# Raw position products one tile earlier in each slot of an attention pipeline, and the maximum copied ahead of the exponentials

## The chip, the cores and the metric

The kernel runs on one core of a Trainium2 chip. The metric is the device time of one execution in microseconds (us). Engines are named as the profile names them: PE is TensorE (PEld its weight loads), DVE is VectorE, ACT is ScalarE, POOL is GpSimd, SP is SyncE, which here only issues DMAs.

## What is computed

The reference is an attention block with relative positions, a layer norm, a mixture of experts and a second layer norm. The change lies in the attention, which takes the first 590 us or so of the execution. Two batches of 1024 tokens, 16 heads of width 8:

```
scores = einsum('bhqd,bhkd->bhqk', Q, K) * scale
c2p = take_along_axis(einsum('bhqd,shd->bhqs', Q, pos_key) * scale, rel_pos)
p2c = take_along_axis(einsum('bhkd,shd->bhks', K, pos_query) * scale, p2c_pos)
scores = scores + c2p + swapaxes(p2c, -1, -2)
probs = softmax(scores, axis=-1)
ctx = einsum('bhqk,bhkd->bhqd', probs, V)
```

`rel_pos` is clipped to 128 positions, so only scores near the diagonal (three blocks of 128 keys for a block of 128 queries) need their own position terms.

## The kernel before

One pair of batch and head is a unit; there are 32 units. The attention runs in slots, one for each unit and a few around them, and a slot has eight steps t = 0 to 7, one for each block of 128 queries. Every engine has its own program, written out in full; only semaphores tie them together, and each engine works in the order in which its program is written. In slot s, several units are in work at once:

- **Natural tiles** (`natural`, L689 to L706), unit s: PE forms the scores of 128 queries by 1024 keys in one of two PSUM buffers `nat` and adds the near position terms from `pskew`. A tile may start when DVE has read the tile two before it.
- **DVE**, unit s, for each tile: a custom add with maximum from `nat` and `skew` into `near` (L910) and a maximum over the far scores (L914). Behind tiles 0 to 3 it also adds the row maximum to two tiles of `near` of unit s-1 (L925, two instructions at a step, table `SUB_AT`). At step 6 it finishes unit s-2 (L884, L888, L891). Behind tile 7 comes what this document calls the **maximum chain**: L929 (maximum), L933 and L935 (its split in two bf16 parts `mparts`, which release PE), L939 (`m_hat`).
- **The maximum's transpose** (L753, step `MT_AT` = 1), unit s-1: PE transposes `mparts` into the PSUM buffer `misc`; ACT copies it to `mrow` (L834) and sends it by its own DMA (L836) into rows of `qst`.
- **Transposed scores** (L728, L735): two half tiles at each step into the two PSUM buffers `tps`, five steps behind; ACT takes their exponentials (L827) into `probs`. A half tile waits for the exponential of the one two before it.
- **Product with the values** (L771) at steps 1, 3, 5 and 7; ACT copies the sum out at step 5 (L844), and PE transposes it at step 6 into `misc` (L786).
- **Raw position products** (L806), unit s+2, in four groups r = 0 to 3 (0 and 1 of kind 0, 2 and 3 of kind 1): PE writes each into `misc` at the step that the table `RAW_AT` gives, and ACT copies it to `raw` (L853). Since all four use `misc`, each waits for the copy of the one before it, and group 0 waits for the copy of the maximum.
- **POOL**, unit s+2, for each kind: eight small `tensor_scalar` into `fix` (L654) and one large `tensor_tensor` (L658, `raw` minus `fix`, 128 x 1024 f32). Kind 0 starts when the copy of group 1 is there, kind 1 follows after a small copy (L628).
- **SP** stores `raw` of each kind into a ring in HBM when POOL is through with it, and reads it back with a shifted stride into `skew` and `pskew`, from which the natural tiles of that unit are formed. Loads of the operands of later units stand in the same queue.

Of the kernel before, what the change touches and what calls it, by code (L numbers as in the profile page):

```python
# [8 lines left out]
ACT = mybir.ActivationFunctionType  # L9
# [4 lines left out]
P = 128  # L14
NT = T // P
# [12 lines left out]
B_L, A_L, B_R, A_R, BASE_ROWS, M_ROW, T_ROWS = 48, 51, 54, 57, 60, 126, 128  # L28
# [407 lines left out]
def attention(nc, a, scr, keep):  # L436
# [3 lines left out]
    with ctx:  # L440
        def sb(name, shape, dt=F32):
            return ctx.enter_context(nc.sbuf_tensor(name, shape, dt))

        def sem(name):
            return ctx.enter_context(nc.semaphore(name))
# [3 lines left out]
        qst, kst = ([keep[n][:, i] for i in range(4)] for n in ("qst", "kst"))  # L449
# [12 lines left out]
        mrow = sb("mrow", [2 * NT, P], BF16)  # L462
# [9 lines left out]
        misc_b = misc[:].bitcast(BF16)  # L472
# [10 lines left out]
        m_step, m_done, mT_done, m_copied, m_rows = (sem(n) for n in ("m_step", "m_done", "mT_done", "m_copied", "m_rows"))  # L483
# [26 lines left out]
        def slots():  # L510
            return range(-SLOTS_BEFORE, UNITS + SLOTS_AFTER)

        def unit(u):
            return 0 <= u < UNITS
# [8 lines left out]
        def t_tiles(s, t):  # L523
            u, i = (s - 1, t - LAG) if t >= LAG else (s - 2, t + NT - LAG)
            return (u, (2 * i, 2 * i + 1)) if unit(u) else (u, ())
# [4 lines left out]
        PVS_AT, FIN_AT = 5, 6  # L530

        MT_AT = 1
        RAW_AT = {2: 0, 3: 1, 4: 2, 5: 3}

        EARLY = SLOTS_BEFORE

# [124 lines left out]
        def _(pe):  # L661
# [79 lines left out]
            for s in slots():  # L741
                for t in range(NT):
# [31 lines left out]
                    if t == FIN_AT and unit(s - 2):  # L774
# [12 lines left out]
                        last.then_inc(finT_done, 1)  # L787
                    if t in RAW_AT and unit(s + 2):

                        u, r = s + 2, RAW_AT[t]  # L790
                        kind, half = r // 2, r % 2
# [18 lines left out]
        @block.scalar  # L810
        def _(act):
            for s in slots():
                for t in range(NT):
                    u, tiles = t_tiles(s, t)
                    for n in tiles:
                        g = 16 * u + n
                        act.wait_ge(t_done, g + 1)
                        if g == 0:

                            for b in range(B):  # L820
                                act.wait_ge(keep["parts_stored"][b], 16 * 6)
                            act.wait_ge(keep["far_stored"], 16)
                            act.wait_ge(keep["rows_in"], 16 * 3)
                        if u >= 1:

                            act.wait_ge(pv_done, 4 * (u - 1) + n // 4 + 1)
                        nc.scalar.activation(probs[:, n, :], tps[n % 2][:], ACT.Exp, scale=SCALE).then_inc(exp_done, 1)  # L827
                    if t == MT_AT and unit(s - 1):
                        u = s - 1
                        act.wait_ge(mT_done, u + 1)  # L830
                        if u >= 1:

                            act.wait_ge(m_rows, 16 * u)
                        nc.scalar.activation(mrow[:], misc_b[0:2 * NT, 0:P], ACT.Copy).then_inc(m_copied, 1)  # L834
                        act.wait_ge(m_copied, u + 1)
                        act.dma_start(qst[u % 4][M_ROW:T_ROWS, :].rearrange("r (t c) -> r t c", c=P), mrow[:])\  # L836
                            .then_inc(m_rows, 16)
                    if t == PVS_AT and unit(s - 2):
                        u = s - 2
                        act.wait_ge(pv_done, 4 * u + 4)  # L840
                        if u >= 2:

                            act.wait_ge(finT_done, u - 1)
                        nc.scalar.activation(pvs[u % 2][:], pv[:], ACT.Copy).then_inc(pv_copied, 1)  # L844
                    if t in RAW_AT and unit(s + 2):
                        u, r = s + 2, RAW_AT[t]
                        kind, half = r // 2, r % 2
                        act.wait_ge(raw_done, 4 * u + r + 1)
                        if u >= 2:

                            act.wait_ge(skew_out[kind], 16 * (u - 1))
                        bank = (misc, tps[0], tps[1], pv)[r] if u < EARLY else misc
                        nc.scalar.activation(raw[u % 2][:, kind, 4 * half:4 * half + 4, :].rearrange("p t s -> p (t s)"),  # L853
                                             bank[:], ACT.Copy).then_inc(raw_copied, 1)
# [607 lines left out]
def build(nc, a, out):  # L1462
# [8 lines left out]
    with ctx:  # L1471
        keep = {}
        for name, shape, dt in (("ident", [P, P], F32), ("swap", [P, P], F32), ("identb", [P, P], BF16), ("cmask", [P, S], F32),
                                ("pmask", [P, S], F32), ("woT", [P, P], F32), ("bo_row", [P, D], F32),
                                ("xb", [P, B * NT, D], F32),
                                ("v", [P, B * NT, D], F32),
                                ("ctx", [P, B * NT, D], F32)):
            keep[name] = ctx.enter_context(nc.sbuf_tensor(name, shape, dt))
        keep["probs"] = ctx.enter_context(nc.sbuf_tensor("probs", [P, 16, QH], F32))

        stacks = ExitStack()
        with stacks:
            keep["tab"] = stacks.enter_context(nc.sbuf_tensor("tab", [P, 2, H, S], BF16))
            keep["qst"] = stacks.enter_context(nc.sbuf_tensor("qst", [T_ROWS, 4, T], BF16))
            keep["kst"] = stacks.enter_context(nc.sbuf_tensor("kst", [T_ROWS, 4, 2, T], BF16))
            for name in ("rawq", "rawk"):
                keep[name] = [stacks.enter_context(nc.sbuf_tensor(f"{name}{i}", [P, T], BF16)) for i in range(2)]
            keep["parts_stored"] = [stacks.enter_context(nc.semaphore(f"parts_stored{b}")) for b in range(B)]
            keep["far_stored"] = stacks.enter_context(nc.semaphore("far_stored"))
            keep["rows_in"] = stacks.enter_context(nc.semaphore("rows_in"))  # L1490
            keep["raw_in"] = [stacks.enter_context(nc.semaphore(f"raw_in{i}")) for i in range(2)]
            prologue(nc, a, scr, keep)
            attention(nc, a, scr, keep)
        ffn(nc, a, keep, out)
# [16 lines left out]
```

## Time and profile before

| | |
|---|---|
| time, median of 3 runs | 811.95 us (808.68 to 814.42) |
| profiled execution | 814.49 us; its span 812.8 us |
| PE busy | 725.4 us (89%) |
| DVE busy | 637.2 us (78%) |
| ACT busy | 489.9 us (60%) |
| POOL busy | 402.6 us (50%) |
| mean granted TensorE clock | 0.958; 1.00 from 100 to 560 us |

The span runs from the first to the last instruction; what lies around it is 1.7 us. The shares are averages over three stages: a prologue of some 66 us, the attention slots up to about 590 us, and the expert stage after them. From 100 to 560 us PE is busy for 445.3 us of 460 and DVE for 428.5.

### The profile page before, as it was taken

The numbers are of one execution on the slowest core, as the hardware profiler recorded it, in microseconds if no ns is written. First come the engines' busy times: TensorE is split into PE (matmuls) and PEld (weight loads), VectorE is DVE, ScalarE is ACT, GpSimd is POOL, SyncE is SP. The second block draws the span as 40 slices with busy tenths as digits, with TensorE's granted clock in tenths as the row PEclk, the third lists the DMA queues.
The fourth block names the chain that finished last, engine by engine and source line by source line (L and its number), as shares of the span: only waits on it lengthen the run. The fifth ranks groups of instructions, "written<-read, shape, count | busy, mean of one in ns | idle before, by whom it ended". The sixth has DMA issues, their size and how long they took to land. (4 is left out here: it accounts for less than half of the span.)

```text
span 812.8 us, 17568 instructions
## 1 busy us (share of the span) xinstructions
PE 725.4 (89%) x5638; PEld 502.1 (62%) x5701; DVE 637.2 (78%) x1613; ACT 489.9 (60%) x906; POOL 402.6 (50%) x684
## 2 busy tenths in 40 slices
PE   6346799999999999999999999999886889999995
PEld 3235566666666666666666666665535758989884
DVE  4835899999999998999999999999916485565565
ACT  5521377666776676767766776676563664455563
POOL 8356557765677566756775677564201820000004
PEclk9759899999999999999999999999997699999999
DMA  6668788768877787778777877786006000000001
GB/s 184 152 201 264 221 240 249 209 210 232 255 209 214 225 251 217 216 216 250 226 215 214 246 234 209 216 245 215 2 1 159 8 0 1 2 2 1 1 1 52
DMA packets 166857, 131.27 MB, mean 162 GB/s; under 512 B 13408, under 2 KB 156384, under 8 KB 166768
## 3 DMA queue, kind: packets, MB, share of 16 engines
q1 hardware_dynamic: 165936, 129.68, 53.9%
q8 instruction: 48, 0.79, 0.4%
q0 software_dynamic: 256, 0.33, 0.2%
q14 instruction: 41, 0.34, 0.1%
q10 hardware_dynamic: 576, 0.13, 0.1%
HBM read 89.02 MB, written 40.83 MB: 160 GB/s over the span
## 5 line engine op out<-in xcount | busy, mean ns | idle before, releaser
L827 ACT ACTIVATE probs<-tps 128x512 f32<-128x512 f32 x512 | 278.4, 595 | 136.3 <-PE tps L735 77.8
L914 DVE TENSOR_REDUCE st<-nat 128x1 f32<-128x640 f32 (+1 forms) x256 | 217.4, 849 | 0.0
L654 POOL TENSOR_SCALAR fix<-cmask,raw 128x128 f32<-128x128 f32 x248 | 95.0, 401 | 167.2 <-ACT raw L853 167.2
L689 PE MATMUL nat<-kst,qst 126*128 126x192 bf16 (+7 forms) x1056 | 155.6, 271 | 21.1 <-DVE st L914 12.0
L910 DVE CUSTOM_DVE_ANT_0 near<-nat,skew 128x384 f32<-128x384 f32 (+1 forms) x256 | 131.5, 514 | 43.4 <-PE nat L702 23.6
L658 POOL TENSOR_TENSOR raw<-raw,fix 128x1024 f32<-128x1024 f32 x62 | 146.4, 2361 | 5.2
L771 PE MATMUL pv<-probs,vst 128*32 128x512 f32 x1024 | 137.2, 608 | 4.9 <-ACT probs L827 0.8
L925 DVE TENSOR_SCALAR near<-near,m_hat 128x384 f32<-128x384 f32 (+1 forms) x256 | 130.5, 551 | 0.0
L735 PE MATMUL tps<-ident,near 128*128 128x128 f32 x704 | 130.3, 274 | 0.0
L689 PEld LDWEIGHTS nat<-kst,qst 126*128 126x128 bf16 x1056 | 78.1, 97 | 82.6 <-issue 73.5
L728 PE MATMUL tps<-qst,kst 128*128 128x512 bf16 (+3 forms) x449 | 123.3, 297 | 3.6 <-ACT probs L827 1.0
L853 ACT ACTIVATE raw<-misc 128x512 f32<-128x512 f32 x122 | 73.2, 600 | 52.1 <-PE misc L806 51.4
L1404 DVE SCALAR_TENSOR_TENSOR hg<-pf,b,h3b 128x512 f32<-128x512 f32 x64 | 47.7, 747 | 67.8 <-ACT h3b L1285 59.4
L654 POOL TENSOR_SCALAR fix<-pmask,raw 128x128 f32<-128x128 f32 x248 | 89.5, 379 | 0.2 <-POOL raw L658 0.2
L735 PEld LDWEIGHTS tps<-ident,near 128*128 128x128 f32 x704 | 81.0, 141 | 12.9 <-issue 0.3
L1285 ACT ACTIVATE h3b<-pf,b 128x512 f32<-128x512 f32 x64 | 43.9, 685 | 67.3 <-PE pf L1184 67.0
L1096 POOL TENSOR_SCALAR y<-y,mv,rstd 128x128 f32<-128x128 f32 x12 | 9.3, 787 | 138.5 <-DVE rstd L1333 138.5
L694 PE MATMUL nat<-ident,pskew 128*128 128x128 f32 x256 | 70.6, 276 | 0.0
L1129 PEld LDWEIGHTS pf<-w,probs 128*128 128x128 f32 x512 | 61.8, 191 | 3.3 <-DVE v L1362 0.4
L1129 PE MATMUL pf<-w,probs 128*128 128x128 f32 x512 | 62.4, 275 | 0.2 <-ACT probs L1262 0.2
L1179 PE MATMUL pf<-x_hi,w_hi 128*128 128x512 f32 x128 | 57.7, 451 | 5.3 <-DVE hg L1404 3.9
L728 PEld LDWEIGHTS tps<-qst,kst 128*128 128x128 bf16 x512 | 49.2, 97 | 19.3 <-ACT probs L827 14.9
(189 smaller groups left out, 957.2 us busy)
## 6 DMA issues: line engine op xcount, KB each, us to landing
skew_ring<-raw SPq DMA_DIRECT2D x64, 512.0 KB, 3.8
skew<-skew_ring SPq DMA_DIRECT2D x32, 1024.0 KB, 6.7
pskew<-skew_ring SPq DMA_DIRECT2D x64, 512.0 KB, 5.8
kst<-kparts SPq DMA_DIRECT2D x32, 96.0 KB
skew_ring<-zeros SPq DMA_DIRECT2D x1, 2048.0 KB
kst<-kparts SPq DMA_DIRECT2D x32, 64.0 KB
qparts<-probs SPq DMA_DIRECT2D x6, 256.0 KB, 3.2
kparts<-probs SPq DMA_DIRECT2D x6, 256.0 KB, 4.3
```

What stands on the lines that cost most here:

```text
L654: last = nc.gpsimd.tensor_scalar(fix[:, t, :], mask[:], r[:, kind, t, col:col + 1], 0.0, ALU.mult, ALU.add)
L658: nc.gpsimd.tensor_tensor(r[:, kind], r[:, kind], fix[:], ALU.subtract).then_inc(rel_done, 1)
L689: nc.tensor.matmul(o[:, at:at + c1 - c0], q[0:M_ROW, t * P:(t + 1) * P], k[0:M_ROW, side, c0:c1], start=at // QH not in started, stop=Fals ...
L728: last = nc.tensor.matmul(o[:, c0 - h0:c1 - h0], k[0:T_ROWS, side, kt * P:(kt + 1) * P], q[0:T_ROWS, c0:c1], start=first, stop=False, skip ...
L735: last = nc.tensor.matmul(o[:, c - h0:c - h0 + P], G[:, qt, x0:x0 + P], ident[:], start=first, stop=True, is_transpose=True, skip_group_ch ...
L771: last = nc.tensor.matmul(pv[32 * j:32 * j + 32, :], vst[u % 2][:, 2 * g + j // 2, :], probs[:, 4 * g + j, :], start=g == 0, stop=g == 3)
L827: nc.scalar.activation(probs[:, n, :], tps[n % 2][:], ACT.Exp, scale=SCALE).then_inc(exp_done, 1)
L853: nc.scalar.activation(raw[u % 2][:, kind, 4 * half:4 * half + 4, :].rearrange("p t s -> p (t s)"), bank[:], ACT.Copy).then_inc(raw_copied, 1)
L910: nc.vector.tensor_tensor_reduce(out=near[u % 2][:, t, x0:x1], in0=nat[t % 2][:, 0:hi - lo], in1=skew[u % 2][:, t, x0:x1], scale=1.0, scal ...
L914: nc.vector.reduce_max(st[:, t, 1:2], nat[t % 2][:, hi - lo:T], AX_X).then_inc(far_done, 1)
L925: nc.vector.tensor_scalar(g, g, m_hat[:, i:i + 1], None, ALU.add).then_inc(sub_done, 1)
L1129: last = nc.tensor.matmul(o[:, i * P:(i + 1) * P], hs[(m + c) % HS][:, i * P:(i + 1) * P], w2[:, e, c, :], start=c == 0, stop=c == 1)
```

## The change

The table of the raw position products gives each of the four groups one step earlier: behind natural tiles 1 to 4, where it was 2 to 5. In ACT's program, the block that copies the maximum and sends it on stands ahead of the two exponentials of step 1, where it stood behind them. Nothing else differs, and the number of instructions is the same.

```diff
         MT_AT = 1
-        RAW_AT = {2: 0, 3: 1, 4: 2, 5: 3}
+        RAW_AT = {1: 0, 2: 1, 3: 2, 4: 3}
...
             for s in slots():
                 for t in range(NT):
+                    if t == MT_AT and unit(s - 1):
+                        u = s - 1
+                        act.wait_ge(mT_done, u + 1)
+                        if u >= 1:
+                            act.wait_ge(m_rows, 16 * u)
+                        nc.scalar.activation(mrow[:], misc_b[0:2 * NT, 0:P], ACT.Copy).then_inc(m_copied, 1)
+                        act.wait_ge(m_copied, u + 1)
+                        act.dma_start(qst[u % 4][M_ROW:T_ROWS, :].rearrange("r (t c) -> r t c", c=P), mrow[:])\
+                            .then_inc(m_rows, 16)
                     u, tiles = t_tiles(s, t)
                     for n in tiles:
...
                         nc.scalar.activation(probs[:, n, :], tps[n % 2][:], ACT.Exp, scale=SCALE).then_inc(exp_done, 1)
-                    if t == MT_AT and unit(s - 1):
...
```

On PE, a slot in the middle of the attention, from the value product of step 1 to the start of natural tile 3, before (`nat0` and `nat1` are the two buffers of the natural tiles, so tile 2 is in `nat0`):

```order
L771 MATMUL pv<-probs,vst1 32x512 x4
L689 MATMUL nat0<-kst,qst 128x192 x2
L689 MATMUL nat0<-kst,qst 128x128
L689 MATMUL nat0<-kst,qst 128x512
L694 MATMUL nat0<-ident,pskew1 128x128
L702 MATMUL nat0<-swap,pskew1 128x2x64
L728 MATMUL tps0<-qst,kst 128x512
L728 MATMUL tps1<-qst,kst 128x128
L735 MATMUL tps1<-ident,near1 128x128 x3
L806 MATMUL misc<-tab,rawq1 128x128 x4
L689 MATMUL nat1<-kst,qst 128x192 x2
```

The same stretch after the change:

```order
L771 MATMUL pv<-probs,vst1 32x512 x4
L806 MATMUL misc<-tab,rawq1 128x128 x4
L689 MATMUL nat0<-kst,qst 128x192 x2
L689 MATMUL nat0<-kst,qst 128x128
L689 MATMUL nat0<-kst,qst 128x512
L694 MATMUL nat0<-ident,pskew1 128x128
L702 MATMUL nat0<-swap,pskew1 128x2x64
L728 MATMUL tps0<-qst,kst 128x512
L728 MATMUL tps1<-qst,kst 128x128
L735 MATMUL tps1<-ident,near1 128x128 x3
L806 MATMUL misc<-tab,rawq1 128x128 x4
L689 MATMUL nat1<-kst,qst 128x192 x2
```

One more group of four stands ahead of tile 2, and the group at the end of this stretch is now group 1, not group 0. At step 5 the piece between the value product and natural tile 6 loses its group.

On ACT, from the exponentials that end at step 0 or 1 to the second raw copy, before:

```order
L827 ACTIVATE probs<-tps 128x512 x8
L834 ACTIVATE mrow<-misc 16x128
L836 DMA qst<-mrow 2x8x128
L827 ACTIVATE probs<-tps 128x512 x2
L853 ACTIVATE raw<-misc 128x512
L827 ACTIVATE probs<-tps 128x512 x2
L853 ACTIVATE raw<-misc 128x512
```

After (the same instructions have other line numbers there: L837 for the exponential, L820 and L822 for the maximum):

```order
L837 ACTIVATE probs<-tps 128x512 x6
L820 ACTIVATE mrow<-misc 16x128
L822 DMA qst<-mrow 2x8x128
L837 ACTIVATE probs<-tps 128x512 x2
L853 ACTIVATE raw<-misc 128x512
L837 ACTIVATE probs<-tps 128x512 x2
L853 ACTIVATE raw<-misc 128x512
```

The copy of the maximum and its DMA moved up past two exponentials, and behind the exponentials of step 1 there now stands the copy of raw group 0.

## Rows read from the trace of the kernel before

**Rows 1.** Timeline of PE: first matmuls of natural tile 0, one row a slot.
```profile
97.10 0.61 PE L689 MATMUL nat<-kst,qst 126*128 126x64 bf16 x3
112.97 0.61 PE L689 MATMUL nat<-kst,qst 126*128 126x64 bf16 x3
...
407.27 0.61 PE L689 MATMUL nat<-kst,qst 126*128 126x64 bf16 x3
...
570.06 0.61 PE L689 MATMUL nat<-kst,qst 126*128 126x64 bf16 x3
```

**Rows 2.** Timeline of PE and PEld in one slot: start us, us, count, [idle <-releaser].
```profile
390.93 0.61 PE L689 MATMUL nat<-kst,qst 126*128 126x64 bf16 x3
...
392.86 0.22 PE L753 MATMUL misc<-identb,mparts 128*128 128x128 bf16 x1
...
393.26 0.10 PEld L728 LDWEIGHTS tps<-qst,kst 128*128 128x128 bf16 x1 [0.21 <-ACT probs L827]
...
394.70 0.61 PE L689 MATMUL nat<-kst,qst 126*128 126x192 bf16 x4
...
396.66 0.60 PE L689 MATMUL nat<-kst,qst 126*128 126x192 bf16 x5 [0.30 <-DVE st L914]
...
402.98 0.40 PE L806 MATMUL misc<-tab,rawk 128*128 128x128 bf16 x4
403.21 0.60 PE L689 MATMUL nat<-kst,qst 126*128 126x192 bf16 x4
```

**Rows 3.** Timeline of DVE in the same slot.
```profile
393.18 2.13 DVE L925 TENSOR_SCALAR near<-near,m_hat 128x256 f32<-128x256 f32 x2
395.23 0.55 DVE L910 CUSTOM_DVE_ANT_0 near<-nat,skew 128x384 f32<-128x384 f32 x1
...
400.17 0.71 DVE L925 TENSOR_SCALAR near<-near,m_hat 128x384 f32<-128x384 f32 x2
...
404.07 0.56 DVE L910 CUSTOM_DVE_ANT_0 near<-nat,skew 128x384 f32<-128x384 f32 x1 [0.78 <-PE nat L702]
...
407.40 0.17 DVE L929 TENSOR_REDUCE mx<-st 128x8 f32<-128x16 f32 x1
```

**Rows 4.** Timeline of POOL in the same slot.
```profile
392.46 2.37 POOL L658 TENSOR_TENSOR raw<-raw,fix 128x1024 f32<-128x1024 f32 x1
400.14 3.05 POOL L654 TENSOR_SCALAR fix<-cmask,raw 128x128 f32<-128x128 f32 x8 [5.32 <-ACT raw L853]
403.27 2.36 POOL L658 TENSOR_TENSOR raw<-raw,fix 128x1024 f32<-128x1024 f32 x1
...
405.81 2.90 POOL L654 TENSOR_SCALAR fix<-pmask,raw 128x128 f32<-128x128 f32 x8
408.80 2.36 POOL L658 TENSOR_TENSOR raw<-raw,fix 128x1024 f32<-128x1024 f32 x1
```

**Rows 5.** Timeline of ACT in the same slot.
```profile
394.63 0.62 ACTq L836 DMA_DIRECT2D qst<-mrow  x1
395.78 1.09 ACT L827 ACTIVATE probs<-tps 128x512 f32<-128x512 f32 x2 [1.18 <-remote]
396.75 0.60 ACT L853 ACTIVATE raw<-misc 128x512 f32<-128x512 f32 x1
...
399.45 0.60 ACT L853 ACTIVATE raw<-misc 128x512 f32<-128x512 f32 x1 [0.63 <-PE misc L806]
```

**Rows 6.** Timeline of DVE at slots 2, 31 and the end of slot 31.
```profile
97.40 0.31 DVE L935 SCALAR_TENSOR_TENSOR mparts<-mx,mparts 128x8 bf16<-128x8 f32 x1
...
570.60 0.17 DVE L935 SCALAR_TENSOR_TENSOR mparts<-mx,mparts 128x8 bf16<-128x8 f32 x1
...
572.16 0.68 DVE L925 TENSOR_SCALAR near<-near,m_hat 128x256 f32<-128x256 f32 x2
...
583.74 2.32 DVE L891 TENSOR_TENSOR ctx<-csum,crec 128x64 f32<-128x64 f32 x1
```

**Rows 7.** Timeline of POOL at slot 1 and at the end of slot 31.
```profile
89.41 3.22 POOL L654 TENSOR_SCALAR fix<-cmask,raw 128x128 f32<-128x128 f32 x8 [7.08 <-ACT raw L853]
...
581.44 4.54 POOL L638 TENSOR_TENSOR xb<-xb,bo_row 128x2048 f32<-128x2048 f32 x1
```

More of the change, by code:

```diff
@@ L827, in _ @@
                         nc.scalar.activation(probs[:, n, :], tps[n % 2][:], ACT.Exp, scale=SCALE).then_inc(exp_done, 1)
-                    if t == MT_AT and unit(s - 1):
[L829 to L837, printed above, removed]
                     if t == PVS_AT and unit(s - 2):
```

## The prediction

> **What bounds the kernel now.** I read the table of busy shares first: PE 89%, DVE 78%, ACT 60%, POOL 50% of the span, and in the attention PE nearly all the time. So the first guess is that PE sets the slot and that moving its instructions changes nothing. The second view is the list of slot starts [rows 1]: 29 slots from 97.10 to 570.06, 472.96 us, 16.31 each. The first of them takes 15.87. What do the others do with the difference? The third view answers it, PE's timeline inside one slot [rows 2]. That slot is 407.27 - 390.93 = 16.34 long, and its one idle row with DVE as releaser is natural tile 3, 5.73 after the slot's start. Work is pipelined, so the 0.30 shown is not the whole: the slot is 16.34 - 15.87 = 0.47 too long, and I take 0.47 as the price of that wait.
>
> The fourth view, DVE's timeline [rows 3], says why DVE was late for tile 1, for which tile 3 waits. The first pair of L925 takes 2.13 us. Undisturbed, in the last slot with natural tiles, the same pair takes 0.68 [rows 6]. POOL's rows give the cause [rows 4]: its large L658 of kind 1 runs from 392.46 to 394.83. The pair starts at 393.18 and ends at 395.31. If its own work is 0.68, it began at 394.63, so DVE stood still for 1.45 and got going 0.20 before POOL's record ends. In the last natural slot POOL has no such work, and the stall is gone. A second place shows the same: L891, a tensor_tensor of 64 columns, takes 2.32 beside POOL's L638 (581.44 to 585.98) and ends 0.08 behind it [rows 6, 7].
>
> So PE bounds the slot at 15.87, and a collision between POOL and DVE adds 0.47. What the change is worth depends on where POOL's two large instructions fall after it, relative to DVE's.
>
> **The change, in times from the slot's start.** A group of four raw products costs PE 0.23 (402.98 to 403.21) [rows 2]. The number of groups is unchanged, so without waits the slot stays 15.87. Inside it, tile 2 moves from 3.77 to 4.00 (group 0 now stands ahead), tile 3 from 5.73 - 0.47 = 5.26 to 5.49, tile 6 comes at 12.28 - 0.47 = 11.81 (all four groups stand ahead of it in either order) [rows 2].
>
> *POOL.* Kind 0 starts from the copy of group 1. Group 1 now stands where group 0 stood, behind the transposes of step 2. Before, the copy there began 2.05 behind tile 2's start (396.75 - 394.70) [rows 2, 5], so now at 6.05, where group 1's copy began at 8.52 (399.45) [rows 5]. That is 2.5 earlier. From that copy to the end of the second L658 it took 408.80 + 2.36 - 399.45 = 11.71 [rows 4, 5]. Now L654 of kind 0 lies beside two pairs of L925 and not one. Beside two it took 3.22 [rows 7], beside one 3.05 [rows 4]. Kind 1's L654 in turn no longer lies beside the maximum chain, as it does now (405.81 to 408.71, chain from 407.40). I take half of the 0.17: 11.80. The second L658 then ends at 17.85, which is 1.98 in the next slot, and covers -0.39 to 1.98. It was 1.53 to 3.90.
>
> *DVE.* The pair of L925 at 2.25 is now free of it, by 0.27. But the maximum chain is not. L929 starts 4.19 behind tile 6 (407.40 - 403.21) [rows 2, 3], so now at 16.00, that is 0.13 in the next slot, and L933 some 0.2 later, at 0.33, in the middle of POOL's instruction. L933 and L935 read two operands in SBUF, as L891 does. That short ones are held up shows in L935: 0.31 beside POOL's small instructions, 0.17 without POOL [rows 6]. How long beside the large one, no row shows. The bounds are nothing, and the whole rest as for L891. I take the rest, which is the nearest row. L933 then begins at 1.98 - 0.20 = 1.78, as late as the pair of L925 was (1.45). The stall has moved from one place to another at its full size.
>
> *Who waits for it.* Two paths. PE's L753 stands at 1.93 and needs L935. L933 and L935 take 0.17 each with a little between them, so L935 ends at 2.15, and PE goes on 0.05 to 0.15 later, at 2.20 to 2.30, 0.27 to 0.37 late. PE waits at this place already for an exponential: weight loads idle 0.21 [rows 2], of which I count 0.10 as time of PE. It leaves 0.17 to 0.27. The other path is the old one, tile 3 on DVE's tile 1: DVE is as late as before, tile 3 would start at 5.73 as before, but it stands at 5.49 now, so 0.24. Both say the same, and only the later counts: 0.22. It does not feed back, for the copy of group 1 and the slot's end get later by the same amount.
>
> *ACT.* The copy of the maximum and its DMA issue (0.28 and 0.62 from their starts) [rows 5] now go ahead of two exponentials of 1.09. These begin at about 3.4, not 2.45, and end by 4.5. The copy of group 0 takes until 5.1. The exponentials of step 2 were due at 4.85 (395.78) and are due at 5.08 plus PE's delay. So it costs nothing. The cover is 0.2 to 0.3; beyond that each 0.1 makes group 1's copy 0.1 later. The two late exponentials are needed by the transposes of step 2 at 4.7 to 5.1. PE's group 0 at 3.77 waits for the copy of the maximum, which is there by 2.8. The DMA of the maximum leaves some 0.8 earlier, and is needed only at step 5.
>
> *SP.* Its stores and reads wait for POOL, so with POOL they come 2.4 earlier against a slot's end. That can only help the natural tiles of the unit. The raw operands are needed 1.3 earlier and were loaded in the slot before. I count zero.
>
> **A rule beside the rows.** The Trainium skill (SBUF — State Buffer, Who interferes with whom) has DVE and GpSimd take turns on a shared port pair: a DVE instruction with two SBUF inputs contends with a GpSimd instruction that reads SBUF. The trace agrees for L891 (2.32 us) and the pair of L925 (2.13). The same page has the holder keep the pair for its whole instruction. By that the wait would last 0.20 longer than the rows show, and the slot would be 16.29, a time of 812; by the rows it ends 0.20 earlier.
>
> **The sum.** A slot of 15.87 + 0.22 = 16.09 in place of 16.31, 29 times: -6.4. The first of the 29 has no loss before; in slot 1, short of work on PE, group 1's copy moves by less than half a microsecond, so POOL may catch the chain of slot 2 later and cost it up to 1 us once: -5.5. Prologue, slot 31 and the expert stage are untouched. The profiled execution (814.49, 1.7 outside the span) would give 809; the median of the runs shown is 2.5 lower, so 811.95 - 5.5 = 806.5.
>
> **Rivals.** *A, the chain slips through.* If L933 and L935 are hardly held, or POOL ends by 1.6, nothing waits and a slot is 15.87: 29 x 0.44 = -12.7, a time of 799. For it: they are tiny, and L935 lost only 0.14 beside small instructions. Against it: L891 is as small and lost 2.1. Chance 0.20.
>
> *B, no gain at all.* The chain's stall is 0.2 longer than I take it (L654 stretched by all of 0.17, ACT's cover gone, a later release): a slot of 16.3, a time of 811 to 813. Chance 0.18.
>
> *C, slower: POOL's first large instruction hits L925 of tiles 6 and 7.* That pair starts 4.94 behind tile 1's L910 (400.17 - 395.23) [rows 3]. The latter comes at some 4.2 to 4.3, so the pair lies at 9.2 to 9.9. L658 of kind 0 starts 3.82 plus 0.17 behind the copy of group 1 (403.27 - 399.45) [rows 4, 5], now 6.27: at 10.26. The gap is 0.35; it was 2.4. If DVE is that much later, or POOL earlier, the pair waits for POOL until 12.4. Then tile 6 (at 12.0) waits for tile 4 until about 14.4, 2.4 a slot. Such a long slot lets POOL finish before the next chain, so it hits every other slot at most: 14 x 2.4 = 34, a time of 840. It decides from 0.35 on. Chance 0.07.
>
> *D, the change does less than it says:* POOL or ACT is kept from starting earlier by a wait that I have missed, the old collision stays, and the time is 812. Chance 0.05.
>
> **The numbers.** The forecast has 0.50, with 804 to 809 as its own range. Faster by over 1% means under 803.8, about what a measurement of this kernel can tell from no change: all of A and about a quarter of the forecast, 0.33. Slower by over 1%: C and some spread, 0.09. The rest is 0.58. The range takes in A and B and the spread of the runs (0.3% either side): 797.5 to 813.
>
> **What the profile would show.** L925's first pair back at 0.7 in nearly all slots. L933 or L935 at 1.5 or more, ending within 0.1 of POOL's L658. PE's row of the maximum's transpose with DVE L935 as releaser, 2.2 to 2.3 behind the slot's start. A slot of 16.1. POOL's L654 of kind 0 starting 7.0 behind the slot's start, not 9.2. I am wrong if L933 and L935 stay at 0.2 with L658 beside them, or if L925 at step 3 shows 2 us or more.

## The result, and the profile after

| | median | runs |
|---|---|---|
| before | 813.12 us | 20 (808.68 to 816.77) |
| after | 808.89 us | 20 (806.35 to 811.30) |

The ratio is 0.9946, 95% interval 0.9933 to 0.9958: half a per cent faster, clear of the measurement but inside the 1% that the prediction called "same". The profiled execution after has a span of 807.1 us and took 808.85.

First the groups of instructions by line, on DVE, in the trace after (count, busy us, mean ns, idle before):

```profile
L925 DVE TENSOR_SCALAR near<-near,m_hat 128x384 f32<-128x384 f32 (+1 forms) x256 | 97.3, 423 | 0.0
...
L933 DVE SCALAR_TENSOR_TENSOR mparts<-mx,zero 128x8 bf16<-128x8 f32 x32 | 44.3, 1384 | 1.4 <-DVE mx L929 0.3
```

The same view before:

```profile
L925 DVE TENSOR_SCALAR near<-near,m_hat 128x384 f32<-128x384 f32 (+1 forms) x256 | 130.5, 551 | 0.0
...
L933 DVE SCALAR_TENSOR_TENSOR mparts<-mx,zero 128x8 bf16<-128x8 f32 x32 | 5.4, 169 | 1.4 <-DVE mx L929 0.3
```

The two lines hold most of what changed on DVE. The pairs of L925 got 33 us shorter in sum, and an instruction on 8 columns got 39 us longer. DVE's lost time did not go away; it stands elsewhere.

PE's natural tile 0 after, one row a slot, for comparison with [rows 1]:

```profile
97.17 0.59 PE L689 MATMUL nat<-kst,qst 126*128 126x64 bf16 x3 [0.66 <-issue]
113.03 0.61 PE L689 MATMUL nat<-kst,qst 126*128 126x64 bf16 x3
...
371.79 0.61 PE L689 MATMUL nat<-kst,qst 126*128 126x64 bf16 x3
387.98 0.61 PE L689 MATMUL nat<-kst,qst 126*128 126x64 bf16 x3
...
565.61 0.61 PE L689 MATMUL nat<-kst,qst 126*128 126x64 bf16 x3
```

A usual slot is 16.19 (371.79 to 387.98), it was 16.34. The 29 slots take 565.61 - 97.17 = 468.44 us, they took 472.96. That is -4.5 of the -5.7 by which the spans differ. Slot 2 starts at the same time in both (97.10 and 97.17), so the rest lies behind the start of slot 31, where the stages are the same and nothing was changed; it is within the scatter of the runs. Of the -4.5, some 27 usual slots at 0.15 each make about -4; the other half microsecond is waits at tile 0, of which the trace before has two (0.51 and 1.04) and the trace after one (0.16) behind slot 2. One trace of each kernel does not tell whether that part belongs to the change.

DVE in the slot that starts at 387.98, for [rows 3]:

```profile
388.44 1.57 DVE L933 SCALAR_TENSOR_TENSOR mparts<-mx,zero 128x8 bf16<-128x8 f32 x1
390.04 0.17 DVE L935 SCALAR_TENSOR_TENSOR mparts<-mx,mparts 128x8 bf16<-128x8 f32 x1
...
391.61 0.68 DVE L925 TENSOR_SCALAR near<-near,m_hat 128x256 f32<-128x256 f32 x2
...
397.27 0.79 DVE L925 TENSOR_SCALAR near<-near,m_hat 128x384 f32<-128x384 f32 x2
```

POOL in the same slot, for [rows 4]:

```profile
387.63 2.35 POOL L658 TENSOR_TENSOR raw<-raw,fix 128x1024 f32<-128x1024 f32 x1
...
395.04 3.25 POOL L654 TENSOR_SCALAR fix<-cmask,raw 128x128 f32<-128x128 f32 x8 [5.05 <-ACT raw L853]
398.37 2.37 POOL L658 TENSOR_TENSOR raw<-raw,fix 128x1024 f32<-128x1024 f32 x1
400.68 0.24 POOL L628 COPY vst<-v 128x64 f32<-128x64 f32 x1
400.92 2.81 POOL L654 TENSOR_SCALAR fix<-pmask,raw 128x128 f32<-128x128 f32 x8
```

PE in the same slot, for [rows 2]:

```profile
390.27 0.23 PE L753 MATMUL misc<-identb,mparts 128*128 128x128 bf16 x1 [0.20 <-DVE mparts L935]
...
391.05 1.06 PE L771 MATMUL pv<-probs,vst 128*32 128x512 f32 x8
...
392.29 0.60 PE L689 MATMUL nat<-kst,qst 126*128 126x192 bf16 x4
...
393.78 0.60 PE L689 MATMUL nat<-kst,qst 126*128 126x192 bf16 x5
```

Read them together. POOL's L658 runs from 387.63 to 389.98. L933 starts at 388.44, while it runs, and ends at 390.01, 0.03 behind POOL. The pair of L925, 0.68, is free. PE's L753 stands at 2.29 of the slot, not 1.93, with DVE's L935 as releaser; tile 3 has lost its wait row. Tile 3 stands at 5.80, it stood at 5.73.

### The profile page after: what moved, and what is told of

Same layout as the page of the kernel before. It is cut to its first block and busy times, and to the rows that moved or that the text cites. A ratio compares the mean times of both kernels' runs of the same rounds, so it can differ in the third digit from the quotient of the medians.

```text
span 807.1 us, 17631 instructions
## 1 busy us (share of the span) xinstructions
PE 731.7 (91%) x5701; PEld 503.7 (62%) x5701; DVE 641.6 (79%) x1613; ACT 492.0 (61%) x906; POOL 406.3 (50%) x684
## 5 line engine op out<-in xcount | busy, mean ns | idle before, releaser
L837 ACT ACTIVATE probs<-tps 128x512 f32<-128x512 f32 x512 | 278.3, 595 | 120.8 <-PE tps L735 100.1
L914 DVE TENSOR_REDUCE st<-nat 128x1 f32<-128x640 f32 (+1 forms) x256 | 217.6, 850 | 0.0
L654 POOL TENSOR_SCALAR fix<-cmask,raw 128x128 f32<-128x128 f32 x248 | 100.8, 427 | 157.6 <-ACT raw L853 157.6
L910 DVE CUSTOM_DVE_ANT_0 near<-nat,skew 128x384 f32<-128x384 f32 (+1 forms) x256 | 131.7, 515 | 34.5 <-PE nat L706 18.6
L658 POOL TENSOR_TENSOR raw<-raw,fix 128x1024 f32<-128x1024 f32 x62 | 146.6, 2365 | 5.2
L728 PE MATMUL tps<-qst,kst 128*128 128x512 bf16 (+3 forms) x512 | 139.8, 305 | 1.7 <-ACT probs L837 1.0
L735 PE MATMUL tps<-ident,near 128*128 128x128 f32 x704 | 128.4, 274 | 0.0
L925 DVE TENSOR_SCALAR near<-near,m_hat 128x384 f32<-128x384 f32 (+1 forms) x256 | 97.3, 423 | 0.0
L654 POOL TENSOR_SCALAR fix<-pmask,raw 128x128 f32<-128x128 f32 x248 | 87.1, 377 | 0.2 <-POOL raw L658 0.2
```

The lines of the kernel that those rows point to most:

```text
L654: last = nc.gpsimd.tensor_scalar(fix[:, t, :], mask[:], r[:, kind, t, col:col + 1], 0.0, ALU.mult, ALU.add)
L658: nc.gpsimd.tensor_tensor(r[:, kind], r[:, kind], fix[:], ALU.subtract).then_inc(rel_done, 1)
L728: last = nc.tensor.matmul(o[:, c0 - h0:c1 - h0], k[0:T_ROWS, side, kt * P:(kt + 1) * P], q[0:T_ROWS, c0:c1], start=first, stop=False, skip ...
L735: last = nc.tensor.matmul(o[:, c - h0:c - h0 + P], G[:, qt, x0:x0 + P], ident[:], start=first, stop=True, is_transpose=True, skip_group_ch ...
L910: nc.vector.tensor_tensor_reduce(out=near[u % 2][:, t, x0:x1], in0=nat[t % 2][:, 0:hi - lo], in1=skew[u % 2][:, t, x0:x1], scale=1.0, scal ...
L914: nc.vector.reduce_max(st[:, t, 1:2], nat[t % 2][:, hi - lo:T], AX_X).then_inc(far_done, 1)
```

## Experiments

The theory: POOL's large L658 keeps DVE from starting an instruction that reads two operands in SBUF, or a pair like L925. What a collision costs depends on which DVE instruction is hit and how soon PE needs something behind it. The rivals were the two edits taken apart, the earlier DMAs, and PE's order in itself.

**e1, the table alone; e2, ACT's order alone.**

```diff
 # e1: the kernel before with
-        RAW_AT = {2: 0, 3: 1, 4: 2, 5: 3}
+        RAW_AT = {1: 0, 2: 1, 3: 2, 4: 3}
 # e2: the kernel after with
-        RAW_AT = {1: 0, 2: 1, 3: 2, 4: 3}
+        RAW_AT = {2: 0, 3: 1, 4: 2, 5: 3}
```

> Only the table of the raw products is changed, ACT's order is as before. Theory (POOL's large L658 of kind 1 collides with DVE; the stall moved from the pair L925 to L933, and PE waits for L935 0.33 us a slot where it waited 0.47 at tile 3): all of the change's gain is here, a slot of 16.15 to 16.2, ratio to before 0.9946 within 0.002, about 808.5. Rival (the copy of the maximum ahead of the exponentials is needed to let group 0 start at step 1): group 0 waits for the copy of the maximum, PE loses some 0.3 a slot more, ratio 1.00 to 1.005. Rival (the gain is the earlier reads of the position tables): the same ratio as the theory gives, but with other waits gone.

> Only ACT's order is changed, the raw products stand at steps 2 to 5 as before. Theory: POOL starts as before, the pair L925 takes 2.1 and tile 3 waits as before; a slot of 16.3, ratio 1.000 within 0.002. Rival (ACT's order is what gains): ratio 0.995. The copy of raw group 0 comes earlier or not at all, so POOL cannot start earlier than before.

e1 measured 0.9962 (0.9944 to 0.9980), e2 0.9985 (0.9969 to 1.0001). ACT's order by itself gives nothing that can be told from zero: a usual slot of e2 is 16.35. The table alone gives a gain, but not all of it. There I was wrong: a usual slot of e1 is 16.27, where I had expected 16.15 to 16.2. PE's row for group 0 in e1 shows a second effect, behind the value product of step 1:

```profile
359.03 1.06 PE L771 MATMUL pv<-probs,vst 128*32 128x512 f32 x8
360.17 0.38 PE L806 MATMUL misc<-tab,rawq 128*128 128x128 bf16 x4
360.39 0.60 PE L689 MATMUL nat<-kst,qst 126*128 126x192 bf16 x4
```

And ACT, for which group 0 waits:

```profile
358.81 1.08 ACT L827 ACTIVATE probs<-tps 128x512 f32<-128x512 f32 x2 [0.53 <-PE tps L735]
359.78 0.25 ACT L834 ACTIVATE mrow<-misc 16x128 bf16<-16x128 bf16 x1
```

With the maximum copied behind the exponentials, the copy ends at 360.03 and group 0 starts at 360.17, 1.14 behind the value product; after the change it stands 1.00 behind (391.05 to 392.05). Slots go from 16.34 to 16.27 by the table and to 16.19 with ACT's order, so each half is worth about 0.07 of a slot, ACT's only once group 0 stands at step 1: 2 us of the 4.4. The first rival had the right place and a quarter of its size. The two ratios' intervals overlap, so this split rests on the slots, not on the times.

**e3 and e4, POOL's large instruction made small.** L658 works on one column of each tile and not 128, in the kernel after (e3) and before (e4); the correction of the other columns is left out.

```diff
-                    nc.gpsimd.tensor_tensor(r[:, kind], r[:, kind], fix[:], ALU.subtract).then_inc(rel_done, 1)
+                    nc.gpsimd.tensor_tensor(r[:, kind, :, 0:1], r[:, kind, :, 0:1], fix[:, :, 0:1], ALU.subtract).then_inc(rel_done, 1)
```

> The changed kernel with L658 on one column of each tile and not 128, so that the correction of the other columns is left out. Takes POOL's large instruction away, leaves its place, waits and DMAs. Theory: L933 back at 0.2, L753 without a wait, a slot of 15.87; from 16.15 on average, 29 times, -8 us against the changed kernel: about 800.5, ratio to before 0.984 to 0.986. Rival (what is left of the wait is PE, ACT or DMA order and not POOL): ratio as the changed kernel, 0.995.

> The kernel before with L658 on one column of each tile, the correction of the other columns left out. Theory: the same 15.87 slot as with the changed kernel, ratio 0.984 to 0.986, so that without the collision the two orders are worth the same within 0.2%. Rival (the order of the raw products has a worth of its own): the changed kernel without the collision is faster than this one by 0.3% or more.

e3 measured 0.9847 (0.9817 to 0.9878), e4 0.9833 (0.9804 to 0.9861). In both, slots are 15.87 or 15.88 from the fifth of the 29 to the last but one. DVE in a slot of e3 that starts at 352.49:

```profile
352.86 0.17 DVE L933 SCALAR_TENSOR_TENSOR mparts<-mx,zero 128x8 bf16<-128x8 f32 x1
353.06 0.17 DVE L935 SCALAR_TENSOR_TENSOR mparts<-mx,mparts 128x8 bf16<-128x8 f32 x1
...
354.63 0.67 DVE L925 TENSOR_SCALAR near<-near,m_hat 128x256 f32<-128x256 f32 x2
```

Without the large L658, both stalls are gone and the two orders are worth the same within the intervals. So the order of the raw products has no worth of its own that shows here; what the change is worth comes from where POOL hits DVE. Against the start of a slot, these two kernels also end POOL's work of kind 1 earlier, by 2.6 us (e3) and 3.7 us (e4), so by themselves they would leave the earlier DMAs open as a cause. e5, e7 and e8 do not.

**e5, the collision moved on purpose.** The kernel after, and POOL waits for the maximum chain before L658 of kind 1.

```diff
                     pool.wait_ge(fix_done, rel_count(u, kind))
+                    if kind == 1:
+                        pool.wait_ge(m_hat_done, s + 1)
                     nc.gpsimd.tensor_tensor(r[:, kind], r[:, kind], fix[:], ALU.subtract).then_inc(rel_done, 1)
```

> The changed kernel, and POOL's L658 of kind 1 waits for the maximum chain of DVE (m_hat_done), which is through some 1.0 behind a slot's start. Theory: L658 covers 1.0 to 3.4, the chain is free (L933 0.2), the pair L925 at 2.2 is held for about 1.0 (1.7 in all), but tile 3, which stands at 5.49, is due at 5.2 by it, so PE waits for nothing: a slot of 15.87, about 800.5, ratio to before 0.984 to 0.987. Rival (any overlap of L658 with DVE costs PE the same, wherever it falls): ratio 0.995 or more. Rival (POOL's later end makes pskew late for tile 0): a slot above 16.1 with a wait at tile 0.

It measured 804.34 us, 0.9900 (0.9878 to 0.9922): faster than both kernels, and with e8 the fastest of those here that compute the whole reference. DVE in the slot that starts at 354.30 (lines are two higher here, so L935 is the former L933 and L927 the former L925):

```profile
354.74 0.17 DVE L935 SCALAR_TENSOR_TENSOR mparts<-mx,zero 128x8 bf16<-128x8 f32 x1
...
356.51 1.78 DVE L927 TENSOR_SCALAR near<-near,m_hat 128x256 f32<-128x256 f32 x2
```

POOL:

```profile
355.45 2.36 POOL L660 TENSOR_TENSOR raw<-raw,fix 128x1024 f32<-128x1024 f32 x1 [1.60 <-DVE m_hat L941]
```

POOL works later than in the kernel after by 1.5 us, its DMAs leave later, the pair is held up for 1.1, and a slot is 15.87. So the DMAs of kind 1 leave later than after the change, and the slot is 0.32 shorter: earlier DMAs are not what sets its length. But the time is 0.3% above the upper end of what I expected. The slots show why, in PE's rows of tile 0:

```profile
99.30 0.59 PE L691 MATMUL nat<-kst,qst 126*128 126x64 bf16 x3 [1.90 <-issue]
...
306.70 0.59 PE L691 MATMUL nat<-kst,qst 126*128 126x64 bf16 x3 [0.63 <-issue]
322.56 0.61 PE L691 MATMUL nat<-kst,qst 126*128 126x64 bf16 x3
```

Slot 2 starts 2.1 later than after the change (97.17), and a few later slots wait at tile 0 for 0.1 to 0.7. Tile 0 waits for loads and position reads. SP issued the second position read for the slot of 306.70 just ahead of 298.59, and such reads take up to 9.0 us to land in this run (median 5.9), which reaches 307. It fits, but no row names that read as the releaser, so it is an inference.

**e6, the large instruction cut in eight.**

```diff
-                    nc.gpsimd.tensor_tensor(r[:, kind], r[:, kind], fix[:], ALU.subtract).then_inc(rel_done, 1)
+                    for t in range(NT):
+                        last = nc.gpsimd.tensor_tensor(r[:, kind, t], r[:, kind, t], fix[:, t], ALU.subtract)
+                    last.then_inc(rel_done, 1)
```

> The changed kernel, L658 split in eight instructions of 128 columns, the same work. Theory (the holder keeps the port for one instruction): DVE gets in between two of them, L933, L935 and L939 lose at most 0.35 each, L935 is done by 1.3 and L753 at 1.93 does not wait; the pair L925 may lose 0.6, tile 3 is not reached: a slot of 15.87 to 15.95, ratio 0.984 to 0.988. POOL takes about 0.6 longer for each kind. Rival (DVE is kept out until POOL has a pause): L933 1.5 or more as before, ratio 0.995 to 1.005.

It measured 0.9934 (0.9912 to 0.9955). DVE, in the slot that starts at 338.81 (again two lines higher):

```profile
339.22 0.17 DVE L935 SCALAR_TENSOR_TENSOR mparts<-mx,zero 128x8 bf16<-128x8 f32 x1
339.43 0.17 DVE L937 SCALAR_TENSOR_TENSOR mparts<-mx,mparts 128x8 bf16<-128x8 f32 x1
339.63 0.32 DVE L941 TENSOR_TENSOR m_hat<-mparts 128x8 f32<-128x8 bf16 x1
...
341.08 1.18 DVE L927 TENSOR_SCALAR near<-near,m_hat 128x256 f32<-128x256 f32 x2
```

POOL:

```profile
339.47 3.53 POOL L659 TENSOR_TENSOR raw<-raw,fix 128x128 f32<-128x128 f32 x8
```

Slots are 15.87 at their usual. But this slot does not show the cut at work on the chain. With kind 0 longer as well, POOL's kind 1 starts at 0.66 of the slot, where it started at -0.35, and the chain's first two instructions are through ahead of it. In most slots e6 is therefore free of the collision for the same reason as e5: POOL comes later. The pair of L925 loses 0.5, which is also what a whole L658 at that place would cost it (over at 3.02, the pair due at 2.27, the release 0.2 ahead). What the cut itself does is seen in the six slots in which POOL does come first, such as the one that starts at 258.07:

```profile
258.62 0.38 DVE L935 SCALAR_TENSOR_TENSOR mparts<-mx,zero 128x8 bf16<-128x8 f32 x1
```

POOL:

```profile
258.51 3.41 POOL L659 TENSOR_TENSOR raw<-raw,fix 128x128 f32<-128x128 f32 x8
```

The former L933 loses 0.21 there and not the rest of the 3.41, so DVE does get in between two pieces, and the rival falls. POOL takes 3.4 to 3.6 us for what took 2.36, more than the 0.6 that I had counted, and more slots wait at tile 0 (seven of its rows by 0.15 to 1.7). The mechanism was as expected, the time was not: the gain on the slot went in part to that wait. How much of the gain is the cut and how much POOL's lateness, e6 does not separate.

**e7, a dose.** The kernel after with a memset into a tile of its own ahead of kind 0.

```diff
+                    if kind == 0:
+                        nc.gpsimd.memset(idle[:], 0.0)
                     for t in range(NT):
                         last = nc.gpsimd.tensor_scalar(fix[:, t, :], mask[:], r[:, kind, t, col:col + 1], 0.0,
```

> The changed kernel with a memset of 128 x 256 into a tile of its own ahead of POOL's kind 0, some 0.3 us, as a dose. Theory: both L658 come 0.3 later, the second still begins ahead of L933, so L933 takes 1.9 and not 1.57 and each slot from 3 to 30 gets 0.3 longer, about 16.5: +8 us on the changed kernel, ratio to before 1.004 to 1.006, slower than before. Rival (POOL's lateness is absorbed, or the change's gain comes from elsewhere): ratio 0.995 as the changed kernel.

It measured 818.27 us, 1.0069 (1.0053 to 1.0085): slower than before. Usual slots are 16.47, 0.28 longer than after, for a memset that takes 0.31. In the slot that starts at 327.94 (lines are three higher here), the former L933 takes 1.93, as expected, and PE's row for the maximum's transpose stands at 2.57, where it stood at 2.29:

```profile
328.32 1.93 DVE L936 SCALAR_TENSOR_TENSOR mparts<-mx,zero 128x8 bf16<-128x8 f32 x1
```

PE:

```profile
330.51 0.23 PE L756 MATMUL misc<-identb,mparts 128*128 128x128 bf16 x1 [0.48 <-DVE mparts L938]
```

The whole of POOL's delay comes back as slot time, as the theory has it. This is one dose, so it gives no curve. POOL's second L658 ends at 2.29 of a slot, still 1.6 earlier than in the kernel before, so POOL's stores leave earlier than there and the slot is longer all the same.

**e8 and e9, the pairs moved, not POOL.** The four pairs of L925 one step later, in the kernel before (e8) and after (e9).

```diff
-        SUB_AT = {0: (0, 1), 1: (2, 3), 2: (4, 5), 3: (6, 7)}
+        SUB_AT = {1: (0, 1), 2: (2, 3), 3: (4, 5), 4: (6, 7)}
...
-                        if t == 0:
+                        if t == 1:
                             v.wait_ge(m_hat_done, u + 1)
```

> The kernel before with the four pairs of L925 one step later (behind tiles 1 to 4 and not 0 to 3); POOL, PE and ACT as before. It moves the instruction that is hit, not the one that hits. Theory (what counts is whether the held instruction stands ahead of something PE needs soon): tile 1 is read before the first pair, so tile 3 does not wait; L658 covers 2.0 to 4.4 of a slot, the pair at 3.5 is held for at most 0.8, and the chain stays free: a slot of 15.87 with some waits at tile 0 for the late position reads, ratio 0.984 to 0.990. Rival (DVE's lost time counts wherever it falls): the pair is still held, ratio 0.995 to 1.0.

> The changed kernel with the pairs one step later. Theory: nothing is won on the chain (L933 still at 1.5, PE 0.33 late), and the pair of tiles 6 and 7 now stands at about 10.2 of a slot, where POOL's first L658 covers 10.3 to 12.6: it is held up to 2 us in part of the slots (rival C of the prediction), tile 7 waits for tile 5, and the chain comes late: slower than the changed kernel, ratio to before 0.998 to 1.03. Rival (moving the pairs is good in itself): ratio 0.985 to 0.99 as for the kernel before with its pairs moved.

e8 measured 806.71 us, 0.9909 (0.9887 to 0.9931), with slots of 15.87 and some waits at tile 0: as good as e5 within the intervals, by one table and the wait that goes with it. DVE in the slot that starts at 354.38:

```profile
357.96 0.67 DVE L925 TENSOR_SCALAR near<-near,m_hat 128x256 f32<-128x256 f32 x2
```

POOL:

```profile
355.69 2.38 POOL L658 TENSOR_TENSOR raw<-raw,fix 128x1024 f32<-128x1024 f32 x1
```

POOL's instruction stands at 1.31, where it stood at 1.53; the chain is through ahead of it, and the pair starts as it ends. I had expected it at 2.0 and the pair held for up to 0.8; the pair takes 0.67, so it is not held at all. POOL's program is unchanged and its place nearly so, and the slot is 15.87: the collision is what made it longer, not POOL's place by itself.

The same edit in e9 measured 865.15 us, 1.0626 (1.0601 to 1.0652), outside what I expected. DVE in the slot of 353.04 to 371.16:

```profile
359.05 0.68 DVE L925 TENSOR_SCALAR near<-near,m_hat 128x256 f32<-128x256 f32 x2
...
364.71 2.74 DVE L925 TENSOR_SCALAR near<-near,m_hat 128x384 f32<-128x384 f32 x2
```

and, at the end of the slot ahead of it:

```profile
352.24 2.31 DVE L891 TENSOR_TENSOR ctx<-csum,crec 128x64 f32<-128x64 f32 x1
```

POOL:

```profile
352.11 2.36 POOL L658 TENSOR_TENSOR raw<-raw,fix 128x1024 f32<-128x1024 f32 x1
...
364.61 2.37 POOL L658 TENSOR_TENSOR raw<-raw,fix 128x1024 f32<-128x1024 f32 x1
```

PE:

```profile
355.91 0.59 PE L689 MATMUL nat<-kst,qst 126*128 126x192 bf16 x3 [1.44 <-DVE st L914]
```

Both large instructions hit: the first, 0.10 ahead of the pair of tiles 6 and 7, costs 2.0; that makes DVE late, so that L891 falls on the second and loses another 2.1. Tiles 7 and 1 then wait on DVE. A slot is 18.11, in nearly every one: only the first and the last of the 29 are shorter.

## Why the prediction was right, point by point

**What bounds the kernel** held: PE at 15.87, plus one collision. e3, e4, e5, e6 and e8 remove or move the collision in five ways, and all have 15.87 as their usual slot.

**POOL's place** came out to a few hundredths: kind 0 starts at 7.06 (predicted 7.0, before 9.21), the second L658 ends at 2.00 of the next slot (predicted 1.98), beside two pairs L654 takes 3.25 (3.22). Rival D, that POOL or ACT would not start earlier, falls with it.

**The chain is held for the whole rest** was the step taken over from another instruction, L891, and it held: L933 ends at 2.03, it was to start at 1.78 and take 0.17. Rival A falls with it. L933's own work is 0.17, and it ends 0.03 behind POOL (390.01 to 389.98); L891 in e9 ends 0.08 behind (354.55 to 354.47) with all of its own work in it. So in the records the release shows some 0.14 ahead of POOL's end here, and 0.2 ahead with the pairs. The Trainium skill (SBUF — State Buffer, Who interferes with whom) has the port pair held for the whole instruction; the trace agrees but for these 0.14 to 0.2. The rule that the prediction took from there, for a DVE instruction with two SBUF inputs, fits L933 and L891. It does not cover the pair of L925, which reads one tensor and a column of scalars; that the pair is held rests on its rows (2.13 beside L658, 0.68 without).

**The size** was mis-sized: 0.22 a slot where 0.32 was measured (16.19 - 15.87). L935 ended at 2.23, not 2.15, and L753 came 0.36 late, near the top of my 0.27 to 0.37. Of the wait for an exponential at that place I had credited 0.10. The value product stood here before:

```profile
393.70 1.07 PE L771 MATMUL pv<-probs,vst 128*32 128x512 f32 x8
```

From L753 (392.86) to it, it was 0.84; now it is 0.78, so 0.06 was there. The loss at the value product is 0.30, above even the upper end of my 0.17 to 0.27. Over the slots it makes -4.5, not -6.4. The 1 us that I had set against it for slot 2 was not lost there: that slot takes 15.86, though it began with 0.66 of waiting at tile 0. So two errors offset each other in part, which is luck. The sum was -5.5, the ratio says -4.4. The time of 808.89 lies within the 804 to 809, at its edge; the three runs that I started from had a median 1.2 below that of the twenty.

**ACT costs nothing** was right, but said too little: by e1 its half of the change is worth 0.07 of the 0.15 that a slot got shorter.

**Rival B**, no gain, did not come, though the chain's stall was on its side of the estimate. **Rival C** lay 0.35 off and did not come after the change; the pair there ended 0.3 ahead of L658 (397.27 + 0.79 to 398.37). e9 shows that it was real, and that my price for it was wrong. I had it undo itself in the next slot, at most every other slot. In e9 the late DVE meets POOL's second instruction instead, and the two hits lock in. It is not the same kernel, so how rival C would have run in the changed one stays open.

## What to carry over

When two engines share something and both run in a fixed rhythm, place matters more than length: the same POOL instructions of 2.4 us cost 0.47, 0.32, nothing or, with both of a slot hitting, 2.2 a slot, by which DVE instruction they fell on. So lay out the other engine's long instructions on the same time axis before moving anything that starts them, and look past the one that is hit now to the next small instruction that something waits for. Then move the collision on purpose to where the slack is (e5, e8), and check the next bound, here the position reads for tile 0.

## What the runs showed of the hardware

- A DVE instruction on 8 columns, 0.17 us by itself, takes 1.57 when it starts 0.81 into a POOL tensor_tensor of 2.35 on SBUF, and 1.93 when it starts 0.45 into it (e7). Its own length says nothing of its cost.
- L914 and L910, whose main operand lies in PSUM, and L884 ran beside the same POOL instruction at their usual time (0.82, 0.56 and 0.30 us beside the L658 of [rows 4] that starts at 403.27).
- A long POOL instruction cut in eight lets DVE in between the pieces (the former L933 takes 0.38 in six slots of e6, 0.17 by itself), at 1.0 to 1.2 us more of POOL's time for 1024 columns.
